# Recurrent stage of a perceiver layer: groups of four heads, and the squared lengths in one run

### Which function is being tuned?

```python
h = rmsnorm(x, rms1_w)
q = short_conv(h @ Wq, conv_q_w).reshape(b, t, H, DK)
k = short_conv(h @ Wk, conv_k_w).reshape(b, t, H, DK)
v = short_conv(h @ Wv, conv_v_w).reshape(b, t, H, DV)
q, k = (l2norm(q), l2norm(k))
g = -jnp.exp(A_log) * jax.nn.softplus(h @ Wa + dt_bias)
beta = jax.nn.sigmoid(h @ Wb)
o = gated_delta_rule(q, k, v, g, beta)     # a scan over the 64 tokens of a sequence
gate = (h @ Wg).reshape(b, t, H, DV)
o = rmsnorm(o, gnorm_w) * jax.nn.silu(gate)
o = o.reshape(b, t, VD) @ Wo
h2 = x + o
```

### What was edited?

Work is arranged in groups of four heads where the widths gain by it. Three value units of 128 channels hold four heads (before: four of 96). The gate is projected once per two iterations with 384 columns (before: each time with 192). The output is scaled into `og` for four heads, turned into three full chunks of 128 rows, split into high and low parts, and projected in the next even iteration with fp32r weights (`wo_hi`, `wo_lo`) into the banks `PJ`, where it was done in each iteration in plain f32 into the working banks. All matmuls of the squared lengths of one iteration stand in one run near its end. The weights and taps come packed, one transfer each, and the raw weights of gate and output share a tile. `decay` and `at` are put in the memory of `resid`, which is saved to DRAM ahead of the stage and loaded again at its end; the decays are scaled in place. The uses of `PJ` are numbered by a list in program order.

```diff
+QUADS, VCH = GP // 2, 3
+UNITS = 2 * GP + VCH * QUADS
+TAP_COLS = TAPS * UNITS + VCH
...
-        raw_v = m.sb("d_raw_v", [P, DCH, 2 * DV])
-        raw_g, raw_o = m.sb("d_raw_g", [P, DCH, 2 * DV]), m.sb("d_raw_o", [DV, 2, D])
+        raw_v = m.sb("d_raw_v", [P, 2, DCH, P])
+        raw_go = m.sb("d_raw_go", [P, VCH * D])
-        wv_hi, wv_lo = m.sb("d_wv_hi", [P, DCH, 2 * DV], F32R), m.sb("d_wv_lo", [P, DCH, 2 * DV], F32R)
-        wg_hi, wg_lo = m.sb("d_wg_hi", [P, DCH, 2 * DV], F32R), m.sb("d_wg_lo", [P, DCH, 2 * DV], F32R)
+        wv_hi, wv_lo = m.sb("d_wv_hi", [P, 2, DCH, P], F32R), m.sb("d_wv_lo", [P, 2, DCH, P], F32R)
+        wg_hi, wg_lo = m.sb("d_wg_hi", [P, DCH, 4 * DV], F32R), m.sb("d_wg_lo", [P, DCH, 4 * DV], F32R)
+        wo_hi, wo_lo = m.sb("d_wo_hi", [P, VCH, D], F32R), m.sb("d_wo_lo", [P, VCH, D], F32R)
...
-        decay, decay_m = m.sb("d_decay", [P, NU, T]), m.sb("d_decay_m", [P, NU, T])
-        at, af, ag = (m.sb("d_" + k, [P, NU, T]) for k in "at af ag".split())
+
+        decay, at = (resid[:, 4 * k:4 * k + 4, :].rearrange("p n (u t) -> p (n u) t", t=T) for k in range(2))
+        af, ag = (m.sb("d_" + k, [P, NU, T]) for k in "af ag".split())
...
-            def lengths(p, quarter):
-
-                u = lengths_of(p)
-                t, first = quarter // 2, 4 * (quarter % 2)
+            def lengths(p, t):
+
+                u = use["len", p]
                 need(pe, "squared", 2 * p + t + 1)
-                if quarter == 0:
+                if t == 0:
                     need(pe, "pj_freed", u - 1)
-                for n in range(first, first + 4):
+                for n in range(NT):
                     o = n * 4 + 2 * t
                     last = nc.tensor.matmul(PJ[:, u % 2, o:o + 2], (sq, sk)[t][:, n * P:(n + 1) * P], head_sel[:], start=True, stop=True)
-                if quarter == 3:
-                    last.then_inc(s["pj_filled"], 1)
+                if t == 1:
+                    last.then_inc(s["lengths_done"], 1)
+
+            def out_proj(quad, k):
+                u = use["out", quad, k]
+                need(pe, "pj_freed", u - 1)
+                need(pe, "wo_ready", quad + 1)
+                need(pe, "ot_ready", VCH * quad + VCH)
+                for n in range(2):
+                    toks = slice((2 * k + n) * P, (2 * k + n + 1) * P)
+                    terms = [(x_, y, c) for c in range(VCH) for x_, y in ((ot_hi, wo_hi), (ot_hi, wo_lo), (ot_lo, wo_hi))]
+                    for q, (x_, y, c) in enumerate(terms):
+                        last = nc.tensor.matmul(PJ[:, u % 2, n * D:(n + 1) * D], x_[:, c, toks], y[:, c, :], start=(q == 0), stop=(q == len(terms) - 1))
+                last.then_inc(s["out_done"], 1)
...
+            def gate_proj(quad, g):
+                bank = (A, C)[g % 2]
+                if g == 0:
+                    need(pe, "wg_ready", quad + 1)
+                    need(pe, "weighed", 4 * quad + 1)
+                if g >= 2:
+                    need(pe, "gate_ready", 4 * quad + g - 1)
+                else:
+                    need(pe, "og_read", 4 * quad - 1 + g)
+                for k in range(2):
+                    n = 2 * g + k
+                    terms = [(x_, y, c) for c in range(DCH) for x_, y in ((hi, wg_hi), (hi, wg_lo), (lo, wg_hi))]
+                    for q, (x_, y, c) in enumerate(terms):
+                        last = nc.tensor.matmul(bank[:, k, 0:4 * DV], x_[:, c, n * P:(n + 1) * P], y[:, c, :], start=(q == 0), stop=(q == len(terms) - 1))
                 last.then_inc(s["gate_done"], 1)
...
+            def o_turn(quad, c):
+                i = 2 * quad + 1
+                need(pe, "og_ready", 2 * i + 2)
+                if c == 0:
                     need(pe, "zb_ready", 2 * i + 1)
                     if i + 1 < GP:
                         need(pe, "vn_ready", 2 * (i + 1) + 2)
+                elif c == 1:
+                    need(pe, "og_read", 2 * i + 2)
+                    if quad + 1 < QUADS:
+                        need(pe, "gate_ready", 4 * (quad + 1) + 4)
                 else:
-                    need(pe, "og_read", 2 * i + 2)
-                    if i + 1 < GP:
-                        need(pe, "gate_ready", 2 * (i + 1) + 2)
-                need(pe, "og_ready", 2 * i + half + 1)
-                out = (B_, C)[half][:].rearrange("p a (k t) -> p (a k) t", t=P)
-                for k in range(8):
-                    last = nc.tensor.transpose(out[0:DV, k], og[:, 8 * half + k, :], ident[:])
+                    need(pe, "ot_ready", VCH * quad + 1)
+                out = (B_, C)[c % 2][:].rearrange("p a (k t) -> p (a k) t", t=P)
+                for n in range(NT):
+                    last = nc.tensor.transpose(out[:, n], og[:, n].rearrange("p h c -> p (h c)")[:, c * P:(c + 1) * P], ident[:])
                 last.then_inc(s["turned"], 1)
 
-            def out_proj(i, half, between=None):
...
             for i in range(GP):
-                j = i + 1
+                j, quad, even = i + 1, i // 2, i % 2 == 0
                 inner, far = j < GP, j + 1 < GP
+                results = even and quad >= 1
                 if inner:
                     pairs(j, 0)
                 y_stage(i)
                 if inner:
                     pairs(j, 1)
-                    project(j, 2, 0)
+                first, second = VCH * quad + (2 if even else 3), VCH * quad + 4
+                if inner:
+                    project("v", first, 0)
                 z_stage(i)
                 if inner:
-                    project(j, 2, 1)
+                    project("v", first, 1)
                 u_stage(i, 0)
-                if inner:
-                    project(j, 3, 0)
+                if results:
+                    out_proj(quad - 1, 0)
+                elif not even and far:
+                    project("v", second, 0)
                 u_stage(i, 1)
                 w_stage(i, 0)
-                if inner:
-                    project(j, 3, 1)
+                if results:
+                    out_proj(quad - 1, 1)
+                elif not even and far:
+                    project("v", second, 1)
                 w_stage(i, 1)
                 d_stage(i, 0)
                 if far:
-                    project(j + 1, 0, 0)
+                    project("q", j + 1, 0)
                 d_stage(i, 1)
                 o_stage(i, 0)
                 if inner:
                     v_turn(j, 0)
                 o_stage(i, 1)
                 if far:
-                    project(j + 1, 0, 1)
+                    project("q", j + 1, 1)
                 if inner:
                     v_turn(j, 1)
-                    gate_proj(j, 0)
-                if far:
-                    project(j + 1, 1, 0)
-                if inner:
-                    gate_proj(j, 1)
-                if far:
-                    project(j + 1, 1, 1)
-                o_turn(i, 0)
-                if far:
-                    decay_sums(j + 1)
-                o_turn(i, 1)
-                out_proj(i, 0, (lambda k: lengths(j + 1, k)) if far else None)
-                out_proj(i, 1)
+                if even:
+                    if far:
+                        project("k", j + 1, 0)
+                        project("k", j + 1, 1)
+                        decay_sums(j + 1)
+                    if results:
+                        out_proj(quad - 1, 2)
+                        out_proj(quad - 1, 3)
+                    if far:
+                        lengths(j + 1, 0)
+                        lengths(j + 1, 1)
+                else:
+                    if far:
+                        gate_proj(quad + 1, 0)
+                        project("k", j + 1, 0)
+                        gate_proj(quad + 1, 1)
+                        project("k", j + 1, 1)
+                        gate_proj(quad + 1, 2)
+                    o_turn(quad, 0)
+                    if far:
+                        gate_proj(quad + 1, 3)
+                        decay_sums(j + 1)
+                    o_turn(quad, 1)
+                    if far:
+                        lengths(j + 1, 0)
+                        lengths(j + 1, 1)
+                    o_turn(quad, 2)
+            for k in range(4):
+                out_proj(QUADS - 1, k)
...
+            def ot_copy(quad, c):
+                need(act, "turned", VCH * quad + c + 1)
+                need(act, "out_done", 4 * quad)
+                nc.scalar.activation(ot_hi[:, c, :].rearrange("p (a t) -> p a t", a=2), (B_, C)[c % 2][:], ACT.Copy,
+                                     scale=gnorm[:, c:c + 1]).then_inc(s["ot_hi_ready"], 1)
...
+            def add(quad, k):
+                u = use["out", quad, k]
+                need(dve, "out_done", 4 * quad + k + 1)
+                dst = total[:, 2 * k:2 * k + 2].rearrange("p n d -> p (n d)")
+                nc.vector.tensor_tensor(dst, dst, PJ[:, u % 2, :], ALU.add).then_inc(s["pj_freed"], 1)
...
+            def ot_rest(quad, c):
```

(197 more changed lines are left out.)

470 lines of the change are left out of this document (244 added, 226 removed).

### What does the profiler show before the change?

The page is one execution under the profiler, slowest core; times in us unless marked ns, Lnnn a source line. Parts: engine busy times, 40 slices in busy tenths (PEclk is TensorE's granted clock), DMA queues, the critical chain, the costliest instruction groups (busy, mean ns, idle before and its releaser), DMA issues. The chain is left out here.

```text
span 1891.7 us, 42342 instructions
## 1 busy us (share of the span) xinstructions
PE 1632.2 (86%) x18100; PEld 1344.4 (71%) x18100; DVE 1157.9 (61%) x1692; ACT 867.0 (46%) x1085; POOL 794.5 (42%) x939
## 2 busy tenths in 40 slices
PE   7589999999999984369999999999999999974924
PEld 6457777777777763258888888888888888874712
DVE  6467777777777724255566566655656665533397
ACT  4324545554544521244454555445455544532235
POOL 0247687687687530534433433443343244301010
PEclk9779999999999987578899999999999999987956
DMA  5231221222221000011011111111111111001010
GB/s 206 52 63 36 53 48 40 47 50 44 43 54 36 16 1 2 21 30 31 21 30 29 32 31 35 36 23 28 35 26 30 35 36 27 18 14 46 0 59 23
DMA packets 232710, 70.28 MB, mean 37 GB/s; under 512 B 210316, under 2 KB 227532, under 8 KB 231500
## 3 DMA queue, kind: packets, MB, share of 16 engines
q1 hardware_dynamic: 232524, 67.59, 16.6%
HBM read 41.07 MB, written 7.34 MB: 26 GB/s over the span
## 5 line engine op out<-in xcount | busy, mean ns | idle before, releaser
L893 DVE TENSOR_REDUCE a_chunk_max<-a_ps_r 128x1 f32<-128x402 f32 x512 | 287.4, 575 | 123.6 <-PE a_ps_r L712 112.9
L1780 DVE SCALAR_TENSOR_TENSOR d_conv<-d_pj,d_taps,d_conv 128x496 f32<-128x496 f32 (+5 forms) x384 | 279.2, 731 | 122.6 <-ACT d_conv L1624 113.5
L850 ACT ACTIVATE a_probs<-a_ps_s 128x1024 f32<-128x1024 f32 (+1 forms) x208 | 213.4, 1026 | 259.9 <-PE a_ps_s L740 250.2
L657 POOL TENSOR_TENSOR a_probs_lo<-a_probs 128x1024 bf16<-128x1024 f32 x128 | 241.1, 1894 | 69.1 <-ACT a_probs L850 68.8
L712 PE MATMUL a_ps_r<-a_k_both,a_q_twice 128*128 128x402 f32 x512 | 204.6, 405 | 29.3 <-DVE a_chunk_max L893 17.9
L739 PE MATMUL a_ps_s<-a_q_twice,a_k_both 128*128 128x512 f32 (+1 forms) x416 | 177.3, 426 | 0.0
L740 PE MATMUL a_ps_s<-a_q_max,a_k_hi 72*128 72x512 f32 (+1 forms) x416 | 166.0, 399 | 0.0
L1515 PE MATMUL d_r<-d_raw_o,d_ot 96*128 96x256 f32 x512 | 165.5, 477 | 0.4 <-ACT d_ot L1686 0.4
L756 PE MATMUL a_ps_acc<-a_v_hi,a_probs 128*128 128x65 bf16 (+1 forms) x1664 | 152.4, 195 | 0.1
L757 PE MATMUL a_ps_acc<-a_v_lo,a_probs 128*128 128x64 bf16 (+1 forms) x1664 | 150.2, 194 | 0.0
L712 PEld LDWEIGHTS a_ps_r<-a_k_both,a_q_twice 128*128 128x128 f32 x512 | 99.8, 195 | 64.3 <-DVE a_chunk_max L893 30.7
(11 more groups left out here) (347 smaller groups left out, 3911.8 us busy)
## 6 DMA issues: line engine op xcount, KB each, us to landing
f_wts<-in_L_xattn_packed_dram SPq DMA_DIRECT2D x8, 1056.0 KB, 14.2
a_q_twice<-q_split SPq DMA_DIRECT2D x32, 256.0 KB, 5.9
a_k_hi<-a_k_both SPq DMA_DIRECT2D x16, 400.2 KB, 3.9
a_kv<-in_ctx_dram SPq DMA_DIRECT2D x16, 384.0 KB
a_q_max<-q_split SPq DMA_DIRECT2D x16, 256.0 KB, 3.4
inv_back<-d_inv_both SPq DMA_DIRECT2D x16, 256.0 KB, 2.0
d_x_both<-inv_back SPq DMA_DIRECT2D x128, 32.0 KB, 2.4
d_raw_v<-in_L_attn_Wv_dram SPq DMA_DIRECT2D x16, 192.0 KB, 2.6
```

The source lines that it names most:

```text
L657: nc.gpsimd.tensor_tensor(probs_lo[0:w, g % LO_RING, :], probs[0:w, g % RING, :], upper[0:w, g % RING, :], ALU.subtract).then_inc(s["lo_po ...
L850: nc.scalar.activation(probs[0:width(k), g % RING, :], ps_s[g % 2][0:width(k), :], ACT.Exp).then_inc(s["exp_done"], 1)
L893: nc.vector.tensor_reduce(chunk_max[:, rows, c:c + 1], bank[:, 0:MC], AX_X, ALU.max).then_inc(freed[u % 2], 1)
L1780: ins = nc.vector.scalar_tensor_tensor(out=dst, in0=src[:, :, 0:T - d], scalar=taps[0:rows, t, TAPS - 1 - d:TAPS - d], in1=dst, op0=ALU.mu ...
```

### How fast was the old version?

| | |
|---|---|
| median of three | 1894.64 us (1893.26 to 1895.79) |
| profiled execution, its span | 1893.39 us, 1891.7 us |
| busy in the span | TensorE 86%, VectorE 61%, ScalarE 46%, GpSimd 42% |
| 1100 to 1500 us (within the stage) | TensorE 392.85 of 400 us, VectorE 250.03, ScalarE 209.44, GpSimd 156.08; granted clock 0.94 |

### What was predicted before the run?

TensorE was taken to bound the recurrent stage; savings of 17.5 us per two iterations, 140 us in all, less 56 us of VectorE waits, with small changes in setup and the last projection, gave 1808 us, range 1768 to 1848.

### What happened to the run time?

Faster: a run takes 1.5% less time than it did.

The changed kernel takes 1864.64 us (1863.92 to 1874.50) against 1894.68, a ratio of 0.9854 (0.9820 to 0.9887): 30 us less, where 87 were forecast.

A forecast was written before the change was run, and what follows sets the result against it.

The forecast's parts named there:

- TensorE bounds the stage: Recurrent stage: one iteration of two heads, 54.6 us, sixteen times, runs almost without a TensorE gap.
- The output projection in fp32r saves 5.7 us an iteration: Output projection, 72 fp32r matmuls of 256 columns per four heads: 8.4 us instead of 19.8 over two iterations, saving 11.4.
- The fall moves to the pairs and the joining stage, behind the new run of lengths: Granted clock of 0.55 moves to the short pair and inverse matmuls after the lengths: no gain, perhaps 1 us of loss.
- The gate saves 1.25 us, the value units 1.45, the turns of the output 0.35: TensorE savings over two iterations: gate at 384 columns 2.5 us, three full-width value units 2.9, turns of the output 0.7.
- The turns of the values stay as they are: Transposes of the values in the recurrent stage: the prediction gives no term or size for them.
- VectorE makes TensorE wait, 5 us in even iterations and 1 to 2 in odd ones: Projections of q and k: waits for a free PSUM bank, then squares of k; about 3.5 us an iteration, 56 us.
- The strongest way to slower, 1905 us: Clock near 0.55 from lengths through next projections, VectorE waits every iteration: 9 to 10 us an iteration lost; slower 0.04.

### Why the prediction missed

The main cause of the 30 us: TensorE's work at full clock fell from 50.18 to 46.15 us an iteration, and of these 4.0 us the low clock (1.75 more) and waits (0.43 more) took back 2.2, leaving 1.85 us in each of the twelve steady iterations, 22 us; the other 8 come from the start and the end of the stage. These figures are read from start to start of TensorE's matmuls over twelve iterations in the middle of the stage, with half of each stretch at the low clock taken as lost. The forecast was 1808 us, with 1768 to 1848 as its range; 1864.64 lies outside.

- *TensorE bounds the stage.* Right for the changed kernel as it stands: in the twelve iterations it is busy 616 of 633 us, VectorE 385.
- *The output projection in fp32r saves 5.7 us an iteration.* Wrong. The work measures 4.46 us (4.2 forecast), so the rows were read rightly for the new form. The step that failed is the old form: of its 9.92 us, 2.63 were time lost to the low clock. At full clock it saves 2.83. The trace speaks against a fall that the projection brings by itself: the clock was 1.00 from 1233 to 1238 us, fell where its matmuls stood between those of the squared lengths, and came back near 1245.3 while it was still running. No run kept the old projection with the lengths elsewhere, so this stays read and not shown. The prediction said that this fall would move and bring no gain, and had already counted it as a gain in the sum. The loss did move, to pairs, joining stage and the projection of v, and grew from 3.41 to 5.16 us an iteration; "perhaps 1 us of loss" was counted nowhere. The 2.63 us taken as gone and the 1.75 us of growth are 4.4 us an iteration, 70 us over sixteen: the largest error of the sum.
- *The fall moves to the pairs and the joining stage, behind the new run of lengths.* Right, and shown: with the lengths of k apart from those of q by an output or gate projection, and nothing left out, the kernel takes 1845.87 us, 19 less, and the low clock costs 2.62 us. With one projection put between lengths and pairs it takes 1851.88. That the lengths are the only cause is not shown: with all but one of their matmuls left out 3.69 us were still lost, but there TensorE also waited for ScalarE ahead of the pairs in every iteration, 18.0 us in twelve. The Trainium skill, TensorE: Matmul & The Clock Gate, section "What's actually happening", says that the clock follows how busy the array has been of late. The traces agree where TensorE stood idle: with the lengths split and the turns of the values in order of shape, a wait of 3.31 us was followed by a granted clock of 0.56. In the changed kernel the recorded busy time does not tell of the fall: TensorE was busy 4.00 of 4.00 us ahead of it, most of that in short matmuls, and 10.20 of 10.20 us at the clock of 0.50.
- *The gate saves 1.25 us, the value units 1.45, the turns of the output 0.35.* Measured at full clock 1.13, 1.65 and 0.36: right.
- *The turns of the values stay as they are.* Not even named, and wrong: cut into units of 128 channels, a pair of heads needs a transpose of 128 channels and one of 64, in turn, and a run of eight takes 1.85 us, not 0.8: 2.16 us more an iteration. With those of one shape put together it takes 0.98. The Trainium skill, TensorEngine Tiling (Array Packing), section "Key Properties", says that a change of the tiling mode drains TensorE. By that rule it is the change between the two sizes that costs, and the trace of the reordered turns agrees: 1.85 us against 0.98 for eight transposes.
  Mending it won nothing, though: alone the kernel took 1865.39 us, and on top of the split lengths 1859.15 against 1845.87, where TensorE came earlier to the same wait for VectorE (3.31 us instead of 1.98 in the iteration looked at) and the clock fell there. The 2.16 us are in the account of the changed kernel; that they cost it 35 us is not shown.
- *VectorE makes TensorE wait, 5 us in even iterations and 1 to 2 in odd ones.* Right in place and cause, too large: 2.3 us in an even iteration (13.5 us in six) stood at the second projection of k, in odd iterations none of its kind, and TensorE never waited over 0.15 us for the squares of k. All waits together rose by 0.43 us an iteration, not 3.5. By luck, then, that error hid 3 of the 6.5 us by which the clock (4.4) and the turns of the values (2.16) were underrated. With the turns mended the same wait was 3.4 us (20.6 in six): the slow turns had filled a part of it.
- *The strongest way to slower, 1905 us.* Its mechanism, the low clock through pairs, joining stage and the next projection, is what happened, but the waits did not repeat in every iteration. Counted as the prediction counts, the two took 4.8 us an iteration (2.63 of loss taken as gone, 1.75 of its growth, 0.43 of waits) instead of 9 to 10.

### What carries over to other kernels?

Before a saving is summed from rows, take the low-clock share out of them (duration times one less the granted clock) and carry it as a term of its own: here it did not go when the work that ran slowly was replaced, but moved and grew from 3.41 to 5.16 us an iteration. Keep runs of short matmuls apart by long projections: that gave 19 us here. Work that stands ahead of a wait is not worth shortening unless the wait moves too: here 1.6 us an iteration less of it gave nothing in two kernels and made a third 13 us slower. When operands are cut to full width, see what the leftovers do to shapes that alternate.

### What was not expected of the hardware?

- Transposes of f32 that alternate between 128 channels and 64 take 0.23 us each; in two groups of one size 0.12.
- The granted clock fell to half with TensorE busy without a break, in matmuls of 2, 128 and 32 columns, and stayed there for 10.2 us.
- After the change, executions of one kernel differ more: 1835.98 to 1856.04 us with the decay sums put between the projections of k, where all executions of the kernel before lie between 1891.64 and 1901.18.
